# A graph layer's edge pass: fewer groups of edges picked by TensorE, in lighter steps

### Which function is being tuned?

```python
def comp_layer(x, edge_index, edge_type, rel, w_in, w_out, w_loop, w_rel, loop_rel, bias, gamma, beta):
    n = x.shape[0]
    ne = edge_index.shape[1] // 2
    rel_full = jnp.concatenate([rel, loop_rel], axis=0)

    def direction(idx, etype, W):
        row, col = (idx[0], idx[1])
        norm = compute_norm(row, col, n)
        m = ccorr(x[col], rel_full[etype]) @ W      # rfft, product, irfft
        m = m * norm[:, None]
        return jax.ops.segment_sum(m, row, num_segments=n)
    ...
```

### What does the change do?

Four constants change. Picked groups were numbers 20, 31, 42, ... 185 (16 of them, every 11th), with three blocks beside each of the 9 groups ahead of a picked one. Now they are numbers 25, 39, 53, ... 179 (12 of them, every 14th), with two blocks beside each of the 13 groups ahead. The groups that are no longer picked are gathered by GpSimd.

```diff
         MANY = 4
         OH_S = 8
 
-        PICK_BLOCKS = 3
-        PICK_EVERY = 11
-        PICK_FIRST = 20
-        PICKS = 16
+        PICK_BLOCKS = 2
+        PICK_EVERY = 14
+        PICK_FIRST = 25
+        PICKS = 12
         PICK_RING = 5
         picked = [PICK_FIRST + PICK_EVERY * i for i in range(PICKS)]
```

### Where does the old version spend its time?

How to read it: one execution, slowest core, us unless ns; L and a number is a source line. 1 busy time by engine, 2 the same in 40 slices (tenths; PEclk the granted TensorE clock), 3 DMA queues, 4 the chain that set the end, 5 groups by cost and what they waited for, 6 DMA issues and landing times.

```text
span 3090.2 us, 47102 instructions
## 1 busy us (share of the span) xinstructions
PE 2067.4 (67%) x14232; PEld 1640.0 (53%) x14233; DVE 1828.9 (59%) x4532; ACT 1337.6 (43%) x3335; POOL 1941.3 (63%) x1966
## 2 busy tenths in 40 slices
PE   1068877778585877767677666566666666666677
PEld 0056544444343777766677665455555555555544
DVE  7989999877643665555555543454444545444453
ACT  5289987201111654445444442543333443433322
POOL 0677777602325777777777772777777777777700
PEclk9555576588795666677776776787777787777678
DMA  1000000193002322222222221532232232332282
GB/s 40 1 1 2 2 2 1 31 199 45 6 2 61 84 67 59 60 59 55 64 60 60 60 49 49 127 92 79 76 79 78 76 80 77 81 77 78 60 168 57
DMA packets 173492, 185.69 MB, mean 60 GB/s; under 512 B 67576, under 2 KB 145268, under 8 KB 172497
## 3 DMA queue, kind: packets, MB, share of 16 engines
q1 hardware_dynamic: 103679, 103.80, 15.3%
q0 software_dynamic: 62912, 76.37, 10.1%
q10 hardware_dynamic: 6656, 2.40, 0.3%
HBM read 155.41 MB, written 27.01 MB: 59 GB/s over the span
## 4 chain that ended last, share of the span: by engine, by line
POOL 33%; DVE 22%; PE 19%; issue 17%; DMA 4%; ACT 3%; DVEq 1%; PEldq 0%; ACTq 0%; PEld 0%; SPq 0%; POOLq 0%
POOL adj_again_middle L1704 33%; DVE adj L695 4%; PE psum L1207 4%; DVE oh_dst L724 4%; PE psum L1884 3%; DMA adj_again_middle<-gather_table,gidx_s 3%; PE psum L1935 3%; DVE adj_again_middle L1791 3%; PE psum L1203 2%; ACT sq_src L663 2%; DVE runs L459 1%; ACT oh_src L675 1%; PE psum L1898 1%; DVE rank L468 1%; PE psum L1461 1%
## 5 line engine op out<-in xcount | busy, mean ns | idle before, releaser
L1704 POOL DMA_INDIRECT adj_again_middle<-gather_table,gidx_s x1504 | 1473.2, 980 | 533.9 <-issue 447.4
L1749 ACT ACTIVATE adj_again_middle<-cst,lo_s 128x125 f32<-128x125 f32 x1664 | 527.3, 388 | 1018.2 <-PE psum L1935 1014.7
L1791 DVE TENSOR_TENSOR adj_again_middle<-adj_again_middle,psum 128x256 f32<-128x256 f32 x1176 | 442.5, 418 | 811.9 <-PE psum L1884 351.3
L1884 PE MATMUL psum<-rel_parts,oh_t 128*128 128x96 bf16 (+1 forms) x4704 | 532.9, 275 | 362.5 <-DVE adj_again_middle L1791 213.0
L1935 PE MATMUL psum<-adj_again_middle,oh_s 128*125 x3328 | 666.7, 351 | 156.4 <-DVE adj_again_middle L1854 138.2
L1935 PEld LDWEIGHTS psum<-adj_again_middle,oh_s 128*125 128x125 f32 x3328 | 588.8, 256 | 193.5 <-issue 186.6
L1884 PEld LDWEIGHTS psum<-rel_parts,oh_t 128*128 128x128 bf16 x4704 | 404.5, 121 | 458.3 <-issue 221.1
L302 POOL DMA_INDIRECT sorted_edges<-rec,row_i x392 | 391.8, 999 | 214.1 <-issue 128.3
L770 PE MATMUL psum<-oh_dst,oh_src 128*125 128x300 bf16 (+2 forms) x784 | 332.1, 515 | 74.4 <-DVE oh_dst L724 61.6
L1753 ACT ACTIVATE oh_s<-adj_again_middle,cst 128x500 f32<-128x500 f32 x416 | 296.1, 712 | 13.6
L1898 PE MATMUL psum<-adj_again_first 125*128 125x192 bf16 x1600 | 213.4, 300 | 80.7 <-issue 66.1
(11 more groups left out here) (422 smaller groups left out, 1689.1 us busy)
## 6 DMA issues: line engine op xcount, KB each, us to landing
tb<-sorted_types SPq DMA_DIRECT2D x392, 128.0 KB, 3.1
adj_again_middle<-gather_table,gidx_s POOLq DMA_INDIRECT x1504, 2.6
adj_saved<-adj SPq DMA_DIRECT2D x6, 2734.4 KB
adj_again_middle<-adj_saved SPq DMA_DIRECT2D x3, 2734.4 KB
sorted_edges<-rec,row_i POOLq DMA_INDIRECT x392
adj_again_last<-adj_saved SPq DMA_DIRECT2D x2, 2734.4 KB
adj_again_middle<-sorted_dsts SPq DMA_DIRECT2D x16, 250.0 KB
adj_again_first<-adj_saved SPq DMA_DIRECT2D x1, 2734.4 KB
```

The source lines that it names most:

```text
L1704: nc.gpsimd.indirect_dma_start(gx[q % DEEP][:, k, :], None, table_d[d], bass.IndirectOffsetOnAxis(ap=gidx_s[:, t:t + 1], axis=0),).then_in ...
L1749: sq = nc.scalar.activation(sq_s[:, k, :], iota[:, 0:LO], ACT.Square, bias=lo_s[:, t:t + 1], scale=-1.0)
L1791: mul = v.tensor_tensor(part_prod[:, u * SUB:(u + 1) * SUB, s, :].rearrange("p g (a f) -> p g a f", a=2), rows[:, :, s * d // 2:(s + 1) * ...
L1884: mm = nc.tensor.matmul(rel_bank(i)[:, k * RS:k * RS + W], oh_t[g % (AHEAD + 1)][:, (u * SUB + k) * P:(u * SUB + k + 1) * P], rel_parts[:, ...
```

### How fast was the old version?

| | before |
|---|---|
| time, median of 3 runs | 3091.41 us (3091.2 to 3092.0) |
| profiled execution | 3092.0 us, span 3090.2 us |
| TensorE busy | 2067.4 us (67%) |
| VectorE busy | 1828.9 us (59%) |
| ScalarE busy | 1337.6 us (43%) |
| GpSimd busy | 1941.3 us (63%) |
| mean granted TensorE clock | 0.723 |

### What was predicted before the run?

The prediction took GpSimd's gathers to bound the first pass. It summed 3091.4 + 20.7 for 16 more gathers - 1.7 for a quicker pace = 3110.4 us, between 3106 and 3114 us.

### What happened to the run time?

Change in run time: +0.61%.

The changed kernel takes 3108.58 us (median of 4 runs, 3106.48 to 3116.82), beside 3091.70 us (3091.20 to 3093.97) for the kernel before: 16.9 us more, ratio 1.0061, 95% interval 1.0042 to 1.0082. It is slower, by 0.6%. Its profiled execution took 3110.1 us, with a span of 3108.3 us.

A forecast was written before the change was run, and what follows sets the result against it.

The forecast's parts named there:

- GpSimd bounds the pass: First edge pass: 720 gathers of 988 ns busy set the time; GpSimd waits for VectorE only 2.7 us.
- 16 gathers would add 20.7 us: First pass: 4 more groups go to GpSimd, 16 gathers at 1.293 us each, 20.7 us on the path.
- the work taken from TensorE and VectorE: First pass's picking: 400 matmuls (about 53 us) and 100 one-hots (48 us) fewer, claimed to lie off the path.
- The prediction's rival: TensorE and VectorE hold the pass around picked groups; 26.5 us come off, about 3085 us; faster by over 0.2% got 3%.
- the return through a quicker pace: First pass's gathers: less picking returns a quarter of 16 ns over 736 gathers, 3 us at most, taken as 1.7 us.

### Why was the prediction right, and where it was off?

The main cause of the measured 16.9 us: in the first layer's edge pass the time is set by GpSimd, which issues indirect gathers without a break, and the change gives it 16 gathers more. The row from the first to the last gather grew from 929.7 us (720 gathers) to 943.4 us (736), 13.7 of the 18.1 us between the two traces. Three kernels show that it is their number: with 12 picked groups in the old spread, three blocks beside each group ahead, the row was 942.0 us and the time 3106.60 us, and with no group picked, 64 gathers more than before, it was 991.2 us and the time 3156.75 us, 66 us above the kernel before; with 19 picked groups, 12 gathers fewer than before, it was 918.0 us and the time 3084.65 us, 9.3 us below the kernel before as measured beside it.

That GpSimd bounds the pass was right. It waited for VectorE 2.7 us before and 2.4 us after, while VectorE's waits for a landing gather grew from 106.6 to 137.2 us.

That 16 gathers would add 20.7 us, at the 1.293 us of the old pace, was right as a gross term: 16 gathers more at the old pace are 20.7 us of growth in the row, before the quicker pace is taken off. Undisturbed, a gather is 0.94 us busy with 0.30 us of issue.

That the work taken from TensorE and VectorE would lie off the path was right: their picking took 213.4 and 174.1 us before and 186.8 and 132.8 us after, and none of it came off the pass as such. How much was taken away was sized too high, about 53 us and 48 us where the busy times fell by 26.6 and 41.3 us; off the path that cost the forecast nothing. The prediction's rival, that half of TensorE's saving would come off and the time fall to about 3085 us, has two runs against it: with no picking at all the time rose, and with 19 picked groups GpSimd still waited for the consumers only 3.0 us and the time fell to 3084.65 beside 3093.96 us.

The term that was mis-sized is the return through a quicker pace. The prediction saw that a gather was 988 ns busy in this pass and 972 ns in the second, put the 16 ns down to the picking, and took 1.7 us for a quarter of them over 736 gathers. Measured were 7.0 us (735 steps of 9.5 ns). The step that failed is the yardstick: the second pass is not undisturbed either. There, in the kernel before, the gathers that mostly overlap VectorE's addition of two SBUF tensors (L1854), by 0.3 us or more, last 1.059 us (145 of them), and those beside the product that reads PSUM 0.952 us (319). In the first pass of the kernel before, gathers with VectorE idle beside them last 0.946 us (214 of them). Against that the mean gather, 0.988 us, had not 16 ns of hold-up, but some 42.

What holds the gathers up most is VectorE's making of the one-hots. With these cut to 16 columns, and the matmuls and loads kept, the row of gathers fell from 943.4 to 928.7 us, 14.7 us for 295 one-hots. So 100 one-hots fewer explain about 5 us of the 7. The other 2 us are the size of what differs between executions: the median gather between 1110 and 1700 us lasted 0.947 us in the trace of before and 0.944 us in that of the changed kernel, and 3 ns over 735 gathers are 2.2 us. Why these differ is not shown.

The 0.05 us are no fixed price of a one-hot. With every one-hot made twice the row grew by 3.5 us only, and with each of the 300 waiting for the end of the one before it the row shrank by 9.3 us. What costs is a one-hot that follows another without a gap; the change took away 90 of these (234 before, 144 after).

The Trainium skill states, in "SBUF — State Buffer", section "SBUF: two separate sides", that VectorE and GpSimd share one pair of SBUF ports, held for a whole instruction by whichever engine took it first, and that VectorE takes it when it runs in a two-port mode or, against a GpSimd instruction that reads SBUF, when it has two SBUF inputs. The traces agree for the one-hots, which read and write SBUF (1.090 us beside them, 0.949 us with little beside), for the second pass's addition of 128x512 (1.059 us), and for the products with an operand in PSUM, which hardly disturb a gather (0.952 to 0.961 us). They bear it out less well for the first pass's addition of 128x256, which has two SBUF inputs as well: beside it a gather lasted 0.950 us or less before the change, and 0.990 us only with no group picked. The plainest case stands at the start of the pass, in the kernel before, where VectorE subtracts two SBUF tensors of 125x1600 (L1805):

```profile
1016.83 3.17 POOL L1704 DMA_INDIRECT adj_again_middle<-gather_table,gidx_s  x1 [0.30 <-issue]
...
1017.36 1.82 DVE L1805 TENSOR_TENSOR adj_again_middle<-adj_again_middle,adj_again_first 125x1600 f32<-125x1600 f32 x1
```

The gather ends 0.8 us after the subtraction. Beside a cast of the same size with one SBUF input (L1806, 1.81 us) two gathers took 0.95 us each. That the port is the cause was not isolated; the runs show that the one-hots are, and that they cost little with a gap between them.

The 4.4 us that the traces show ahead of the row and behind it (2.7 and 1.7 us) belong to no step of the sum. The stretch from the last gather to the end was between 1205.6 and 1210.7 us in the eight traces, without a trend in the number of picked groups.

The forecast of 3110.4 us stands beside 3108.58 us measured, and that it came so close is in part luck. By its sum the row of gathers should have grown by 19.0 us; it grew by 13.7. The return was taken some 5 us too small, and some 3 us of that were made up by time outside the row, for which the sum had no term and which moves by a few us from execution to execution.

### What carries over to other kernels?

Find the engine whose row of instructions has no waits, and count what the change adds to that row at its measured pitch, however much idle time the other engines have; here 16 more gathers outweighed a hundred one-hots and 400 matmuls fewer. Then ask what else runs beside that row and stretches its instructions: sort one line's instructions by what another engine does meanwhile, and take the undisturbed ones as the yardstick, not the mean of another stage. Where VectorE works out of SBUF beside a row of indirect gathers on GpSimd, a short gap between its instructions may be worth more than fewer of them; here it was 9.3 us for 300 instructions that stayed as many.

### What was not expected of the hardware?

Making every one-hot twice, 600 and not 300, lengthened the row of gathers by 3.5 us only, and having each of the 300 wait for the end of the one before it shortened the row by 9.3 us, though the mean time of a one-hot did not fall (481 ns and, kept apart, 503 ns). Gathers of 1.15 us or more went from 27 in 470 to 7 in 475. With both changes to VectorE's instructions, GpSimd's loss follows how closely they follow each other rather than how long they take together. Without a gap a one-hot cost the row 0.064 to 0.084 us, with one about 0.01 us.
